# Image 1's middle channels first and its last 64 channels last, with own semaphores for each kind of weights, in a two-image group-norm and convolution kernel

## What was changed

The order of loads for image 1 becomes A, C, D. The five early slots now take C chunks, and the eight D chunks go into slots that image 0 frees, in the order `LATE_D`. D's raw statistics of image 1 get a buffer of their own, which lies over the second half of a scratch tile. The one semaphore of the product matrices becomes two, one for A and D and one for C, and the first use of each kind waits for its own. VectorE's setup is cut into two steps. The lists of steps of all five queues are written anew: POOL has 9 instead of 13 `vertical` steps (what POOL lacks, VectorE does), 4 instead of 5 copies in image 0, and 8 instead of 6 in image 1. `warm` is defined but stands in no list. In the diff below the lists are cut to lines around image 1's statistics and weights.

```diff
@@ -55,8 +55,9 @@
 HAAR_SLOT = SLOTS - 3
 PAD_ROWS = POS * QROWS + 2
 LV_WORDS, PAD_WORDS = QROWS * WIDTH, PAD_ROWS * (QW + 2)
-EARLY_D = HAAR_SLOT - SPARE - POS
-AFTER_CONV = EARLY_D + SLOTS - HAAR_SLOT
+EARLY_C = HAAR_SLOT - SPARE - POS
+AFTER_CONV = EARLY_C + SLOTS - HAAR_SLOT
+LATE_D = (0, 4, 5, 6, 1, 7, 2, 3)
 
 
 def slot_tables():
@@ -65,10 +66,11 @@
     c = [[2 * POS + k for k in range(PLACES)], None]
     freed = [s for q in range(POS) for s in (a[0][q], d[0][q], c[0][2 * q], c[0][2 * q + 1])]
 
-    late = [(D, q) for q in reversed(range(AFTER_CONV, POS))] + [(C, k) for k in range(PLACES)]
+    late = [(C, q) for q in range(AFTER_CONV, PLACES)] + [(D, q) for q in LATE_D]
     left = freed[MORE_STAGES:]
-    d[1] = [SPARE + POS + q for q in range(AFTER_CONV)] + left[:POS - AFTER_CONV][::-1]
-    c[1] = left[POS - AFTER_CONV:len(late)]
+    left[:2] = left[1::-1]
+    c[1] = [SPARE + POS + q for q in range(AFTER_CONV)] + left[:PLACES - AFTER_CONV]
+    d[1] = [left[late.index((D, q))] for q in range(POS)]
     return a, d, c, late, freed[:MORE_STAGES]
 
 
 ACT_ORDER = steps("""
...
-    22, silu_c1 0 9 1 5 8 7 4 2, square_c1 0 8, high1 0, silu_c1 13 14 6, square_c1 2, silu_c1 10, square_c1 5,
...
+    square_c1 12 10, silu_d1 0, square_c1 9 14 3, silu_d1 7 3 6, high1 0, square_c1 8, silu_d1 2, square_c1 1,
+    silu_d1 5 4, square_d1 7, silu_d1 1, square_d1 2, high1 1, empty0 28, square_d1 3 0 1, empty0 30, high1 2 3,
...
 """)
 DVE_ORDER = steps("""
...
-    setup0 0, haar0 0, bn_a0 2, haar0 1 2, bn_a0 3, haar0 3, raw_weights0 0, bn_a0 0 6 1, haar0 4, bn_a0 7 5 4,
...
-    add_a0 1 0, bn_c0 1 5, stats0 1, bn_c0 10, scales0 1, bn_c0 15 0, add_d0 0 2, bn_c0 8, edges0 2, bn_c0 9,
...
-    bn_d1 6 1, stats1 1, add_a1 3, scales1 1, bn_c1 0, add_a1 5, add_d1 5 0, empty0 11, add_d1 7 6, bn_c1 1,
...
-    add_d1 3, add_a1 7, bn_c1 9 10 13 12 15 14, stats1 2, scales1 2, stats2_ad1 0, add_c1 0 9 1, empty0 23,
...
-    27, low1 0, add_c1 10, weights_ad1 0, low1 1, empty0 29, add_c1 15, square_c1 15 11 3, stats2_c1 0, low1 2,
-    weights_c1 0, low1 3, bias1 0, empty1 0, low1 4 5 6 7 8 9, empty1 6, low1 10 11 12 13, empty1 11, low1 14
...
+    setup0 0 1, bn_a0 4 6 7, haar0 0, bn_a0 0, haar0 1 2, bn_a0 2 5, raw_weights0 0, bn_a0 1 3, haar0 3 4,
...
+    4, empty0 19, bn_d1 0, add_c1 12 10 1, empty0 20, bn_d1 1 2 3 7, add_c1 9, stats1 1, empty0 22, scales1 1,
...
+    stats2_c1 0, low1 0, add_d1 5, weights_c1 0, square_d1 5, low1 1, empty0 29, square_d1 4, stats2_ad1 0,
+    weights_ad1 0, low1 2, bias1 0, low1 3 4 5, empty1 1 2, low1 6 7, empty1 4, low1 8 9, empty1 7, low1 10 11,
...
 """)
 PE_ORDER = steps("""
...
-    stats1 2, product_c0 23, product_t0 24, stats2_ad1 0, product_t0 23 25, product_c0 24 25 26, product_t0 26
-    27, product_c0 28 27, product_t0 29 28, product_c0 29, result0 30, product_t0 31, product_t1 0, product_c0
-    31, stats2_c1 0, product_t1 1 2, bias_sums1 0, product_c1 0 1 2, result1 3, product_t1 4 5 6, product_c1 4 5
...
+    product_c0 24, result0 25, product_c0 26, product_t0 26 27, product_c0 27, result0 28, stats2_c1 0, result0
+    29 30, product_c0 31, product_c1 0, stats2_ad1 0, product_c1 1, product_t0 31, bias_sums1 0, product_t1 0 1
+    2 3, product_c1 2 3, product_t1 4 5, product_c1 4 5 6 7, product_t1 6 7 8 9, product_c1 8 9 10 11,
...
 """)
 POOL_ORDER = steps("""
...
-    vertical0 0 2 4 5 6 7, vertical1 0, copy_d0 3, vertical1 1 2 3 4 5, copy_c0 3 4, vertical1 6, copy_c0 5 2,
-    copy_c1 7 2 6 12 3 11
+    vertical0 1 3 7, vertical1 0 1, copy_d0 1, vertical1 3 4, copy_c0 1, vertical1 6, copy_c0 2, vertical1 7,
+    copy_c0 7, copy_c1 2 8 7, copy_d1 0 3 2 4 1
 """)
 SP_ORDER = steps("""
...
-    load_d1 7 5 6, store0 2 3 4 5, load_c1 0, store0 6 7, load_c1 2 1, store0 8, load_c1 3, store0 9, load_c1 6
-    5 4 7, store0 10 11 12 13 14, load_c1 8 11 9, store0 15 16 17, load_c1 10 13 12 15 14, store0 18 19 20 21 22
...
+    load_a1 5, load_c0 4, load_a1 6 3 7 4, store0 0, load_c1 4, store0 1, load_c1 0 2 1 3 6, store0 2, load_c1
+    5, store0 3, load_c1 7, store0 4 5, load_c1 9 11 10, store0 6, load_c1 8, store0 7 8 9, load_c1 15 12 14 13,
+    store0 10 11 12 13 14, load_d1 5 6 0, store0 15, load_d1 4, store0 16 17 18, load_d1 1 2 3 7, store0 19 20
...
 """)
...
@@ -217,6 +218,9 @@
         wt = sb("wt", [P, 3, CHANNELS])
         lhs = sb("lhs", [P, IMAGES, 3, CHANNELS])
         cn = sb("cn", [P, 3 * P + 5 + 9 + 4 * 3 + LANES])
+        with ExitStack() as after_pairs:
+            after_pairs.enter_context(nc.sbuf_tensor("junk_single", [P, CHUNK], FP8))
+            bnst_d = after_pairs.enter_context(nc.sbuf_tensor("bnst_d", [P, 2 * POS, 6], F32))
         junk = sb("junk", [P, 2 * CHUNK], FP8)
         bnst = sb("bnst", [P, 2 * PLACES, 6])
         x1_sums = sb("x1_sums", [P, IMAGES, POS])
@@ -448,7 +453,7 @@
         def _(sp):
             def load(part, n, q):
                 first = (0, POS, 2 * POS)[part]
-                if n and part == D and EARLY_D <= q < AFTER_CONV:
+                if n and part == C and EARLY_C <= q < AFTER_CONV:
 
                     sp.wait_ge(conv_done, IMAGES * PAIRS)
                 elif n and (part, q) in LATE:
@@ -580,8 +593,9 @@
             def product_t(n, e, first=True):
                 if first:
                     wait_bank(n, e)
-                if e == 0:
-                    pe.wait_ge(lhs_ready, 2 * n + 1)
+                if ("ad", n) not in weights_seen:
+                    pe.wait_ge(lhs_ad_ready, n + 1)
+                    weights_seen.add(("ad", n))
                 if n == LAST:
                     return split_products(e, 0, first, not first)
                 q, h = divmod(e // 2, 2)
@@ -591,8 +605,9 @@
             def product_c(n, e, first=False):
                 if first:
                     wait_bank(n, e)
-                if e == 0:
-                    pe.wait_ge(lhs_ready, 2 * n + 2)
+                if ("c", n) not in weights_seen:
+                    pe.wait_ge(lhs_c_ready, n + 1)
+                    weights_seen.add(("c", n))
                 if n == LAST:
                     return split_products(e, 1, first, not first)
                 q, h = divmod(e // 2, 2)
@@ -856,13 +876,20 @@
                                                     in1=P_sb[lanes, t, :], op0=ALU.mult, op1=ALU.add)
                 last.then_inc(weights_made, 1)
 
-            bn_at = (0, 2 * POS, 0)
+            def bn_rows(part, n):
+                if n and part == D:
+                    return bnst_d
+                return bnst[:, 2 * POS:, :] if part == D else bnst
 
             def bn(part, n, q):
-                row = bn_at[part] + 2 * BNS["adc"[part], n].index(("bn_" + "adc"[part], n, q))
+                row = 2 * BNS["adc"[part], n].index(("bn_" + "adc"[part], n, q))
+                to = bn_rows(part, n)
+                if n and part == D and row == 0:
+
+                    dve.wait_ge(squared_act, max(through(SQUARES_ACT, *t) for t in SQUARES_ACT if t[1] == 0))
                 dve.wait_ge(x_in[n][part][q], 16)
                 for h in range(2):
-                    last = dve.bn_stats(bnst[:, row + h, :], chunk_of(part, n, q)[:, h * HALF:(h + 1) * HALF])
+                    last = dve.bn_stats(to[:, row + h, :], chunk_of(part, n, q)[:, h * HALF:(h + 1) * HALF])
                 last.then_inc(dve_step, 1)
@@ -1060,11 +1087,14 @@
                                                     in1=eye_twice, op0=ALU.mult, op1=ALU.add)
                 if n == LAST:
                     last = split_weights(slice(1, 3))
-                last.then_inc(lhs_ready, 1)
+                last.then_inc(lhs_ad_ready, 1)
 
             def weights_c(n):
                 wait_statistics("weights_c", n, 0)
                 less = roots(n, 4, C, 1)
+                if n:
+
+                    dve.wait_ge(bias_mm, n)
                 dve.tensor_tensor(rm2[:, 0:1], less, rs2[:, C:C + 1], ALU.mult).then_inc(rm_ready, 1)
                 scale = rs2[:, C:C + 1]
                 outer = [a.rearrange("p (a b) -> p a b", b=LANES)[:, 0::3, :] for a in (lhs[:, n, 0, :], wt[:, 0, :])]
@@ -1074,7 +1104,7 @@
                                                 op0=ALU.mult, op1=ALU.add)
                 if n == LAST:
                     last = split_weights(slice(0, 1))
-                last.then_inc(lhs_ready, 1)
+                last.then_inc(lhs_c_ready, 1)
 
             def low_part(j):
 ```

More of the change, by code:

```diff
@@ L85 @@
 ACT_ORDER = steps("""
[L86 to L90, removed]
@@ L91 @@
-    square_a1 0, square_d1 5, empty0 16, square_d1 0, empty0 17, square_d1 2, silu_d1 3, square_a1 2, silu_a1 7,
-    empty0 19, square_a1 1, square_d1 7 3, square_a1 7, empty0 20, square_a1 6, empty0 21, square_d1 4, empty0
-    22, silu_c1 0 9 1 5 8 7 4 2, square_c1 0 8, high1 0, silu_c1 13 14 6, square_c1 2, silu_c1 10, square_c1 5,
-    silu_c1 12, square_c1 9, silu_c1 3, square_c1 7, high1 1, silu_c1 11, empty0 28, silu_c1 15, square_c1 12 10
```

(107 more changed lines are left out.)

## What the kernel has to compute

```python
def reference(x, ...):                      # x: (16, 256, 128, 128), fp32
    # layer 0
    x = x + _L0_conv_ref(_gn(x), ...)
    # layer 1
    x = x + _L1_conv_ref(_gn(x), P, mask, eye)
    return x

def _gn(v, G=32, eps=1e-5): ...             # group norm: mean and variance of 8 channels x all pixels

def _L0_conv_ref(x, ...):
    # channels 0..63: Haar transform, a 3x3, 1x3 or 3x1 depthwise convolution of one sub-band, inverse transform
    # channels 64..255: passed on
    y = jnp.concatenate([p_ll, p_lh, p_hl, p_hh, xp], axis=1)
    return jax.nn.silu(y * scale + shift)   # scale, shift: folded batch norm

def _L1_conv_ref(x, P, mask, eye):
    W = jax.nn.softplus(P) * mask + EPS * eye
    return jnp.einsum('oi,bihw->bohw', W, x)
```

## The kernel as it stood

| | before |
|---|---|
| time, median of 3 | 342.77 us |
| profiled execution: its own time / span of its slowest core | 344.45 us / 342.6 us |
| spans of the 8 cores | 333.8 to 342.6 us |
| granted TensorE clock, mean of that core | 0.967 |
| PE / DVE / ACT / POOL busy in the span | 301.4 / 264.0 / 227.5 / 38.9 us |
| chain that ended last, by engine | PE 56%, DVE 20%, DMA 13%, issue 5% |

### Profiler output for the unedited kernel

The page is one execution under the profiler, slowest core; times in us unless marked ns, Lnnn a source line. Parts: engine busy times, 40 slices in busy tenths (PEclk is TensorE's granted clock), DMA queues, the critical chain, the costliest instruction groups (busy, mean ns, idle before and its releaser), DMA issues.

```text
span 342.6 us, 3618 instructions; the slowest of 8 cores (333.8 to 342.6 us)
## 1 busy us (share of the span) xinstructions
PE 301.4 (88%) x1180; PEld 159.9 (47%) x1180; DVE 264.0 (77%) x503; ACT 227.5 (66%) x300; POOL 38.9 (11%) x44
## 2 busy tenths in 40 slices
PE   0198989639799899799999979999699999999994
PEld 0043434214344444244444323434477787777773
DVE  5798999999988995987679879999744645574640
ACT  4007996967999039629949869999646673634643
POOL 1362002465310000000000000122000000000000
PEclk9999999969989999899999998999899999999998
DMA  7999999982886736668879782989533543535354
GB/s 188 308 335 331 354 310 329 339 257 53 168 168 122 234 135 147 283 176 317 289 277 350 224 331 90 235 248 211 199 123 127 232 194 141 227 126 235 152 228 184
DMA packets 21155, 76.90 MB, mean 224 GB/s; under 512 B 2320, under 2 KB 3344, under 8 KB 20496
## 3 DMA queue, kind: packets, MB, share of 16 engines
q1 hardware_dynamic: 19552, 68.28, 56.4%
q0 software_dynamic: 1584, 8.39, 12.4%
HBM read 34.58 MB, written 33.55 MB: 199 GB/s over the span
## 4 chain that ended last, share of the span: by engine, by line
PE 56%; DVE 20%; DMA 13%; issue 5%; ACT 2%; POOL 1%; SPq 1%; ACTq 0%; DVEq 0%; POOLq 0%
PE mm L551 23%; PE mm L543 22%; DVE bnst L865 7%; DMA xs_all<-in_x 5%; PE mm L512 5%; DMA xs_all<-silu 5%; PE bias_scratch L492 4%; DMA out_x<-stage 3%; DVE xs_all L984 2%; DVE small_values L817 2%; ACT silu L678 2%; DVE xs_all L938 1%; DVE silu L990 1%; SPq L457 1%; PE bias_scratch L534 1%
## 5 line engine op out<-in xcount | busy, mean ns | idle before, releaser
L865 DVE BATCH_NORM_STATS2 bnst<-xs_all 128x6 f32<-128x512 f32 x100 | 62.1, 682 | 7.6 <-DMA xs_all<-in_x 7.5
L512 PE MATMUL mm<-xs_all,lhs 128*128 128x512 f32 x96 | 48.3, 658 | 17.6 <-DVE xs_all L938 17.6
L543 PE MATMUL mm<-xs_all,lhs 64*128 64x512 f32 x256 | 60.4, 612 | 0.8 <-ACT stage L731 0.6
L1085 DVE TENSOR_TENSOR parts<-xs_all,parts 128x1024 fp32r<-128x1024 f32 x32 | 38.4, 1221 | 20.8 <-ACT parts L723 20.6
L731 ACT ACTIVATE stage<-mm,small_values 128x1024 f32<-128x1024 f32 x26 | 28.8, 1108 | 32.7 <-PE mm L551 24.5
L702 ACT ACTIVATE junk<-xs_all 128x1024 fp8e4<-128x1024 f32 (+1 forms) x37 | 49.1, 1326 | 1.9 <-DVE xs_all L984 0.7
L543 PE MATMUL mm<-parts 64*128 64x512 f32 x384 | 48.8, 405 | 0.2 <-ACT xs_all L731 0.2
L551 PE MATMUL mm<-parts 128*128 128x512 f32 x192 | 46.5, 396 | 0.0
L723 ACT ACTIVATE parts<-xs_all 128x1024 fp32r<-128x1024 f32 x32 | 32.8, 1052 | 20.3 <-PE mm L551 13.9
L543 PEld LDWEIGHTS mm<-parts 64*128 64x128 f32 x384 | 36.9, 190 | 11.3 <-issue 2.1
L543 PEld LDWEIGHTS mm<-xs_all,lhs 64*128 64x128 f32 x256 | 24.0, 192 | 35.4 <-issue 33.0
(11 more groups left out here) (129 smaller groups left out, 296.8 us busy)
## 6 DMA issues: line engine op xcount, KB each, us to landing
xs_all<-in_x SPq DMA_DIRECT2D x58, 512.0 KB, 13.0
out_x<-stage SPq DMA_DIRECT2D x44, 512.0 KB, 3.1
out_x<-xs_all SPq DMA_DIRECT2D x20, 512.0 KB, 2.8
last_c<-in_x SPq DMA_DIRECT2D x6, 512.0 KB, 19.5
xs_all<-stage POOLq DMA_DIRECT2D x3, 1024.0 KB, 7.0
xs_all<-silu POOLq DMA_DIRECT2D x6, 512.0 KB, 5.2
xs_all<-silu POOLq DMA_DIRECT2D x1, 1024.0 KB, 7.0
last_c<-silu POOLq DMA_DIRECT2D x1, 1024.0 KB, 7.0
```

Of the source, the lines that this page charges most:

```text
L512: last = pe.matmul(conv_bank(pb), tap_matrix(tap), cpad[:, pb * BROWS + dy:pb * BROWS + dy + BROWS, dx:dx + QW], start=tap == 0, stop=tap ...
L543: last = pe.matmul(buffer[:, a * HALF:(a + 1) * HALF], lhs_of[lanes, 1 + i, m * P:(m + 1) * P], chunk[lanes, :], start=first and i == 0, s ...
L865: last = dve.bn_stats(bnst[:, row + h, :], chunk_of(part, n, q)[:, h * HALF:(h + 1) * HALF])
L1085: dve.tensor_tensor(in_two(low_tile(j)), halves(LAST, j)[0], in_two(high_tile(j)), ALU.subtract) \
```

## Expected

The prediction took TensorE to set the time where the change acts, as long as image 1's weights come in time. From 342.8 us it took 4.5 for the tail and added 1.5 for the start: 339.8 us, range 333.5 to 345.5.

## On the chip

The kernel now needs 0.68% more time.

The changed kernel takes 345.23 us, the median of 4 runs (344.91 to 345.91), beside 342.94 us for the kernel before (4 runs, 342.55 to 343.48). The ratio is 1.0068, with a 95% interval of 1.0046 to 1.0091: slower by 2.3 us.

What follows compares the result with a forecast made beforehand.

Steps and rivals of the forecast that it cites:

- The tail behind the last loads gets shorter by 9.8 us: Image 1, after its last loads: 8 silus stand there instead of 16, taking 9.8 us of ScalarE off, and as many additions.
- This is worth 4.5 us, all of it around image 1's weights (235 to 250 us): TensorE, 235 to 250 us: 3.0 of 3.7 idle us gone, about 1.5 of 1.65 us of clock loss regained.
- The last loads wait for the same products, so the loss of 2.2 us around them stays: TensorE, 190 to 205 us: the 2.2 us it lacks stay, as the last loads still wait for image 0's same products.
- The start costs 1.5 us, since most of VectorE's added verticals (the first step of a Haar row) fall into its waits for loads: VectorE, image 0: four verticals and one addition add 8.2 us; most verticals fall into load waits, so 1.5 us is charged.
- The strongest way to the other side: VectorE's full list delays image 0's weights by 8.2 us, giving 346.5 us; slower by over 0.2% had chance 0.28.

## Looking back

### Why the change made the kernel slower

Two costs together outweigh what D last gives, and both are shown by taking them out: the new start, which brings image 0's first product 6.3 us later (115.6 instead of 109.3 us), and the late place of image 1's first C loads. With the old start put back alone, the changed kernel takes as long as the kernel before (1.0000); with these loads alone moved ahead of the first store it does too (1.0005); with both it is faster (0.9855, 338.2 us). "The start" is every step up to image 0's bias, on all five queues, with image 1's A loads and Haar rows. Ratios against the kernel before:

| | image 1 as before (C last) | D last, C's first loads behind the first stores | D last, C's first loads ahead of them |
|---|---|---|---|
| old start | 1 | 1.0000 | 0.9855 |
| new start | 1.0161 | 1.0068 (the change) | 1.0005 |

Read along one path: the new start alone costs 5.5 us (1.0161); image 1's new order, with its first C loads early, gives 5.3 us back (1.0005); having these loads late costs 2.2 us (1.0068). The sum is 2.4 us, and the kernel is 2.3 us slower. The prices depend on one another: late C loads cost 5.0 us where the start is on time (1.0000 beside 0.9855), and the new start costs 2.3 us where these loads are late. So of the 7.3 us that the two cost together, the start has between 2.3 and 5.1 and the loads between 2.2 and 5.0, by which is taken out first; neither is the larger by these runs. Own semaphores, C's products first and who empties which tile were not tried apart; they are all within the 5.3 us.

The forecast was 339.8 us, 3.0 us faster than before. The 345.2 us lie on the other side. Its steps, one by one:

**The tail behind the last loads gets shorter by 9.8 us: right.** With D last, 8 silus and additions follow instead of 16. From the last raw statistics to the last piece of weights it took 44.4 us before (199.4 to 243.8) and 35.1 us after (209.1 to 244.2): 9.3 us less. The other runs agree: 35.1 to 35.6 us in the traces of all six kernels with D last, and 45 us in that of the new start with C last.

**This is worth 4.5 us, all of it around image 1's weights (235 to 250 us): nearly right in size, with luck in how it adds up.** Image 1's new order gives 5.0 us with the old start and 5.3 with the new one, once its loads are early. But around the weights less was won than forecast. 3.0 us of idle time were to go there and 1.5 us that the clock costs. With both costs taken out it was 2.1 us of idle time (3.04 to 0.96, mean over the cores) and about 1.0 us of clock (granted at 0.96 instead of 0.89 over the 15 us); in the change it was 1.0 us of idle time (3.04 to 2.00), and the clock rose to 0.97. The rest was won around the last loads, where the forecast had put nothing.

**The last loads wait for the same products, so the loss of 2.2 us around them stays: wrong, in two ways.** The loss did not stay. From 190 to 205 us TensorE's idle time fell from 2.12 us to 0.19 in the change and to 0.34 with both costs taken out (mean over the cores), and the granted clock rose from 0.95 to 1.00. And the step overlooked when the loads come. The last burst of loads was issued at 194.2 us instead of 181.8 (median over the cores). The shorter tail then starts 9.7 us later, and this takes back all that it had saved: the weights are ready at 244.2 us instead of 243.8. Only part of these 9.7 us is the new start's: with the old start and early C loads the last raw statistics still came 4.8 us later than before (204.2 instead of 199.4 us), the new start adds 3.6 (207.8), the late C loads 1.3 (209.1). The 4.8 us come with the new order and lists of image 1 themselves. In them the last loads stand behind the store of tile 18 instead of tile 17, but whether that does it was not tried.

**The start costs 1.5 us, since most of VectorE's added verticals (the first step of a Haar row) fall into its waits for loads: this step failed.** The start costs 5.5 us with image 1 as before and 5.1 us with image 1's new order and early loads. The price of a vertical was also misread: 1.44 us was the piece of a chain, while the median of that instruction is 0.745 us, so the four are 3.0 us and not 5.8. And moving them is no remedy: with all four back on POOL the kernel took 1.0168 of the time before, slower still. What the traces point to instead is the order of image 0's loads. The last of its 8 D chunks is the 25th chunk loaded instead of the 20th. Five chunks of 512 KB at the 330 GB/s of that stretch are 7.9 us, and VectorE sums up D's statistics at 52.5 instead of 48.2 us. The first D silu follows at 57.8 instead of 54.3 us (core 7), and from there to image 0's weights both ScalarE and VectorE are full (from 60 to 109 us busy for 46.8 and 47.7 of 49 us, against 43.8 and 46.3 before, mean over the cores). That the D loads alone make the start late is argued from these rows and was not isolated; what in the start costs the time stays open. What a run shows is that TensorE's own wait for Haar rows isn't it: with image 1's Haar rows made earlier, its first convolution started 4.1 us earlier, TensorE waited one convolution later instead, and the time stayed at 1.0077.

**The term that was left out: C's first loads.** Before, five loads for image 1 went out ahead of the first store. In the change their successors, of C, stand behind it. From 109 to 120 us the DMA engines are then busy for 4% of the time instead of 60% (mean over the cores). One of the five comes behind the first store, and the other four, with a sixth load, as a burst between the second and the third. With the old start and these loads late, the third store took 8.8 to 11.1 us to land behind that burst, against 5.0 to 6.8 us with the loads early. On the slowest core (7), where it took 11.05 us, the next tile could not be emptied, and TensorE waited for VectorE 3.9 us in one piece. In the changed kernel the same store took 7.0 to 9.2 us, and 4.9 to 7.0 us with the loads early. Loading them ahead of the first store changed 1.0000 to 0.9855 there, and 1.0068 to 1.0005 in the changed kernel. The Trainium skill's page "DMA: Bandwidth & Descriptors", section "Queues, rings and completion order", has each DMA engine take the descriptors of one issuer's ring in their order. By that, a store is taken up only behind the loads issued before it; the trace agrees with its 11.05 us, where the median of that kernel's 44 stores of this kind is 3.1 us.

**The strongest way to the other side was the start's delay, at 346.5 us: the right place, near the number by luck.** It let all 8.2 us of work added to VectorE delay the weights. Image 0's first weights came 2.5 us later (107.0 instead of 104.5 us), its first product 6.3 us, and the run with the four verticals back on POOL was slower. The added addition, the other 2.4 us of that sum, was not tried apart. And the sum has no term for the late C loads, without which the changed kernel took 343.1 us.

### What to carry to other kernels

A reordering that shortens the tail behind the last loads pays only if the tail does not start later by as much: price the start of the tail as well as its length, by following what releases the last loads (here, products of the image before, which themselves began 6.3 us later). When a new list of transfers puts loads behind stores on one queue, look at the stretch in which the DMA engines were idle and at who waits for the store behind the burst; here moving five loads ahead of the first store was worth 2.2 to 5.0 us. And when an engine is seen waiting, advance what it waits for only after asking whether the engine behind is itself full, for otherwise the wait only moves on.

### What the hardware showed beside this

- With the old start, SyncE took 0.43, 0.82, 0.84 and 0.75 us to issue four 512 KB loads in a row behind two stores and a load, while three issued into an idle queue took 1.27 us (0.42 us each). What the burst delayed was the landing of the store behind it, not its issue: it was issued at about 130 us with the loads late or early, and landed about 10 us after that with them late and 6 us with them early (medians over the cores).
- The same vertical step takes one VectorE instruction of 0.745 us or two POOL instructions of 0.69 and 1.27 us. In this kernel it was better on VectorE, even where that engine was the fuller one (with four of them moved to POOL, 1.0168 instead of 1.0068).
